# First tile of the routed experts: loaded at the end of latent attention, and copied ahead of the splits of weights

## The chip, the cores and the metric

The kernel runs on one core of a Trainium2 chip. The metric is the device time of one execution in microseconds (us), the median over several executions.

## The reference

Two layers are computed one behind the other on four sequences of 256 tokens with 256 channels (1024 tokens):

```
xn = layernorm(x)
x  = x + latent_attention(xn) + experts(xn)      # layer 0
xn = layernorm(x)
x  = x + attention(xn) + ternary_ffn(xn)         # layer 1
```

The change lies between the two halves of layer 0. The latent attention has 16 heads (queries from a latent of 192, keys and values from one of 64, rotary parts of 64). The experts are a mixture: each token goes to 2 of 8 experts, and each expert computes

```
f1 = rows @ w1[e]                  # 256 -> 1024
g, u = split(f1)                   # 512 and 512
out = (silu(g) * u) @ w2[e]        # 512 -> 256
```

for its rows, scaled and added per token. A shared expert of width 1024 is added for all tokens. Everything here is in 32-bit floats.

## The kernel before

The program is a row of stages, each a block in which the five engines run their own instruction lists and wait for each other by semaphores: `first_projection`, `latent_attention`, `routed_experts`, `shared_expert`, then the second layer. At the end of a block all engines meet. Products of 32-bit precision are made of three matmuls (`three`, L184 to L186): a tensor is split into a high part, a rounded copy made by ScalarE, and a low part, the remainder that VectorE or GpSimd (the engine POOL of the profile) takes by a subtraction.

**Sorting of rows.** While the latent attention runs, GpSimd scatters the normalized tokens by indirect DMAs (L891, 16 of them) into `expert_rows` in HBM (`L.xs`), where each expert has its own tiles of 128 rows; there are 23 tiles. `L.scattered` counts their landing.

**Latent attention** (L489 to L893). The work is 64 units (8 pairs of heads by 4 sequences by 2 heads), one a step, software-pipelined over scores, softmax, turn, context and output. SP's list (L554 to L578) feeds the rotary swaps and loads packed weights and the w1 of experts 0 to 5; its last entries are the loads of w1 of experts 6 and 7. GpSimd's last entries are the last scatters. The last steps of the pipeline, from step 64 on, have only the tail of softmax, context and output, on TensorE, ScalarE and VectorE. The halves of w1 of experts 0 and 1 are split during this stage (`EARLY` = 2).

**Routed experts** (L1060 to L1297). For each tile i of the 23: `xg` is loaded (L1122), TensorE turns it by two transposes (`turn_x`, L1153), ScalarE copies the high part (`turned_x`, L1219), VectorE takes the low part (L1258), TensorE projects it (`up`, L1160, twice: gate half and up half, each 2 x 3 matmuls of 512 columns), ScalarE applies silu (L1224), VectorE gates (L1272), TensorE turns the result (`turn_a`, L1173; copies at L1229 and L1262) and projects it down with w2 (`down`, L1180). w2 is loaded a tile (L1126) and split by ScalarE (L1214) and GpSimd (L1295). VectorE copies the product to `y` (L1267), and SP stores it (L1146).

The engines' lists are written out by the loop over `STEPS`, from -1 to 26. At step s, TensorE's list has the turn of tile s + 1 first, then the gate half of tile s, the turn of a of tile s - 1, the up half of tile s and the down projection of tile s - 2. ScalarE's and VectorE's lists have, at steps -1 to 4, the split of one expert's w1 in two halves (`split_w1`, L1209 and L1254, for experts 2 to 7), the first half ahead of the copy of tile s + 1, the second at the step's end. Step -1 so has: half split of expert 2, copy of tile 0, other half. On SP, the loop over i from -2 loads tile i + 2 at each round; from the third load on it waits until the tile two before has been turned. The first entry of SP's list is a wait for all 16 scatters (L1118).

Beside this, a planned row of steps (`Ternary`, L899 to L1057) prepares ternary weights of the second layer: SP loads pieces (L978), ScalarE takes magnitude and sign (L985, L986), and VectorE, GpSimd, TensorE and ScalarE work on them at steps given by `tern.plan`.

Of the kernel before, what the change touches and what calls it, by code (L numbers as in the profile page):

```python
# [21 lines left out]
P = 128  # L22
B, S, D = 4, 256, 256
T = B * S
NT = T // P
# [10 lines left out]
TILES = 2 * T // P + E - 1  # L36
# [49 lines left out]
class Layers:  # L86
# [16 lines left out]
    def sem(self, name, ctx=None):  # L103

        sem = self.nc.alloc_semaphore(name)
        if ctx:
            ctx.callback(self.spent.append, sem)
        return sem
# [380 lines left out]
def latent_attention(L):  # L489
# [4 lines left out]
    with ExitStack() as ctx:  # L494
# [28 lines left out]
        sem = lambda name: L.sem(name, ctx)  # L523
# [28 lines left out]
        with nc.Block() as block:  # L552

            @block.sync  # L554
            def _(sp):
                def load_w1(e):
                    sp.dma_start(L.raw1[:, e], L.dram["w1"][e].rearrange("(k p) n -> p k n", p=P)).then_inc(
                        L.raw_landed[e], 16)
# [18 lines left out]
                for e in range(E - SPARE, E):  # L577
                    load_w1(e)  # L578

            @block.tensor  # L580
            def _(pe):
                def aux(n):
# [477 lines left out]
def routed_experts(L, tern):  # L1060
# [2 lines left out]
    nc = L.nc  # L1063
    IDENT = L.ident[:]
    with ExitStack() as ctx:
        xg = [L.sb(f"xg{i}", [P, D], ctx=ctx) for i in range(2)]
        xgh = [L.sb(f"xgh{i}", [P, KD, P], F32R, ctx=ctx) for i in range(2)]
        xgl = [L.sb(f"xgl{i}", [P, KD, P], F32R, ctx=ctx) for i in range(2)]
        raw2 = [L.sb(f"raw2{i}", [P, JI, D], ctx=ctx) for i in range(3)]
# [11 lines left out]
        ta_ps = L.ps("ta_ps", [P, JI, P], ctx=ctx)  # L1081
        d_ps = L.ps("rd_ps", [P, D], ctx=ctx)
        sem = lambda name: L.sem(name, ctx)
        x_landed = [sem("xg_landed0"), sem("xg_landed1")]
        w2_landed = [sem(f"raw2_landed{i}") for i in range(3)]
        x_turned, x_hi, x_lo = sem("x_turned"), sem("x_hi"), sem("x_lo")
        w1_hi, w1_lo, w2_hi, w2_lo = sem("rw1_hi"), sem("rw1_lo"), sem("rw2_hi"), sem("rw2_lo")
# [4 lines left out]
        def wait(eng, s, v):  # L1092
            if v > 0:
                eng.wait_ge(s, v)
# [6 lines left out]
        live = lambda i: 0 <= i < TILES  # L1101
# [5 lines left out]
        with nc.Block() as block:  # L1107

            @block.sync
            def _(sp):  # L1110
                def shared(dst, src, e):
                    sp.dma_start(dst[e][:], L.dram[src][E + e].rearrange("(k p) n -> p k n", p=P)).then_inc(
                        L.shared_landed[e], 16)

                def reload(i, x):
                    sp.dma_start(x[:].bitcast(F32), L.spill[i]).then_inc(L.reloaded, 16)

                sp.wait_ge(L.scattered, 16 * 2 * NT)  # L1118
                for i in range(-2, TILES + 3):
                    if i + 2 < TILES:  # L1120
                        wait(sp, x_turned, i + 1)
                        sp.dma_start(xg[i % 2][:], L.xs[(i + 2) * P:(i + 3) * P, :]).then_inc(x_landed[i % 2], 16)  # L1122
                    if 0 <= i < TILES:
                        wait(sp, down_done, i - 2)
                        w2 = L.dram["w2"][bass.ds(expert(sp, i), 1)].rearrange("e (k p) n -> p (e k) n", p=P)
                        sp.dma_start(raw2[i % 3][:], w2).then_inc(w2_landed[i % 3], 16)  # L1126

                    if i == T // P + 1:
                        sp.wait_ge(u_done, T // P)
                        shared(L.shared1, "w1", 0)  # L1130
                        reload(0, L.XTh)
                    if i == 2 * T // P + 1:
                        sp.wait_ge(u_done, 2 * T // P)
                        shared(L.shared1, "w1", 1)
                        reload(1, L.XTl)
                    if i == 2 * T // P + 3:
                        sp.wait_ge(u_done, 2 * T // P + 2)
                        for e in range(ES):
                            shared(L.shared2, "w2", e)
                    if i == 2 * T // P + 4:  # L1140
                        sp.wait_ge(u_done, 2 * T // P + 3)
                        sp.dma_start(L.w_qkv[:], L.dram["w_qkv"].rearrange("j (k p) n -> p j k n", p=P)).then_inc(
                            L.qkv_landed, 16)
                    if i >= 3:
                        sp.wait_ge(y_ready, i - 2)
                        sp.dma_start(L.ys[(i - 3) * P:(i - 2) * P, :], y[:]).then_inc(L.y_stored, 16)  # L1146
                    if 0 <= i < TILES:
                        for n in tern.loads(i):
                            tern.load(sp, n)
# [54 lines left out]
            @block.scalar  # L1204
            def _(act):
                def split_w1(e, h):
                    act.wait_ge(L.raw_landed[e], 16)
                    m = slice(h * INTER, (h + 1) * INTER)
                    nc.scalar.copy(L.w1h[:, e, :, m], L.raw1[:, e, :, m]).then_inc(w1_hi, 1)  # L1209

                def split_w2(i):
                    act.wait_ge(w2_landed[i % 3], 16 * (i // 3 + 1))
                    wait(act, down_done, i - 1)
                    nc.scalar.copy(w2h[i % 2][:], raw2[i % 3][:]).then_inc(w2_hi, 1)  # L1214

                def turned_x(i):
                    act.wait_ge(x_turned, i + 1)
                    wait(act, u_done, i - 1)
                    nc.scalar.copy(xgh[i % 2][:], tx_ps[:]).then_inc(x_hi, 1)  # L1219

                def silu(i):
                    act.wait_ge(g_done, i + 1)
                    wait(act, a_turned, i - 1)
                    nc.scalar.activation(af[i % 2][:], g_ps[i % 2][:], ACT.Silu).then_inc(silued, 1)  # L1224

                def turned_a(i):
                    act.wait_ge(a_turned, i + 1)
                    wait(act, down_done, i - 1)
                    nc.scalar.copy(ath[i % 2][:], ta_ps[:]).then_inc(a_hi, 1)  # L1229

                for s in STEPS:
                    if splits(s):
                        split_w1(s + 1 + EARLY, 0)
                    if live(s - 1):
                        split_w2(s - 1)
                    if live(s + 1):
                        turned_x(s + 1)
                    if live(s):
                        silu(s)
                    if live(s - 1):  # L1240
                        turned_a(s - 1)
                    if splits(s):
                        split_w1(s + 1 + EARLY, 1)
                    for m in plan(s)["sign"]:
                        tern.sign(act, m)
                    for m in plan(s)["place"]:
                        tern.place(act, m)

            @block.vector
            def _(dve):  # L1250
                def split_w1(e, h):
                    dve.wait_ge(w1_hi, 2 * (e - EARLY) + h + 1)
                    m = slice(h * INTER, (h + 1) * INTER)
                    nc.vector.tensor_sub(L.w1l[:, e, :, m], L.raw1[:, e, :, m], L.w1h[:, e, :, m]).then_inc(w1_lo, 1)  # L1254

                def turned_x(i):
                    dve.wait_ge(x_hi, i + 1)
                    nc.vector.tensor_sub(xgl[i % 2][:], tx_ps[:], xgh[i % 2][:]).then_inc(x_lo, 1)  # L1258

                def turned_a(i):  # L1260
                    dve.wait_ge(a_hi, i + 1)
                    nc.vector.tensor_sub(atl[i % 2][:], ta_ps[:], ath[i % 2][:]).then_inc(a_lo, 1)  # L1262

                def result(i):
                    dve.wait_ge(down_done, i + 1)
                    wait(dve, L.y_stored, 16 * i)
                    nc.vector.tensor_copy(y[:], d_ps[:]).then_inc(y_ready, 1)  # L1267

                def gate(i):
                    dve.wait_ge(silued, i + 1)  # L1270
                    dve.wait_ge(u_done, i + 1)
                    nc.vector.tensor_mul(af[i % 2][:], u_ps[i % 2][:], af[i % 2][:]).then_inc(gated, 1)  # L1272

                tern.identity(dve)
                for s in STEPS:
                    if splits(s):
                        split_w1(s + 1 + EARLY, 0)
                    if live(s - 3):
                        result(s - 3)
                    if live(s + 1):  # L1280
                        turned_x(s + 1)
                    if live(s - 1):
                        turned_a(s - 1)
                    if live(s):
                        gate(s)
                    if splits(s):
                        split_w1(s + 1 + EARLY, 1)
                    for k in plan(s)["dve"]:
                        tern.dve_step(dve, k)
# [815 lines left out]
def build(nc, dram):  # L2105
    with ExitStack() as ctx:
        L = Layers(nc, ctx, dram)
# [12 lines left out]
        L.spilled, L.reloaded = L.sem("xt_spilled"), L.sem("xt_reloaded")  # L2120
        L.raw_landed = [L.sem(f"raw_landed{e}") for e in range(E)]

        W1, W2 = KD * 2 * INTER, JI * D
        L.raw1 = L.sb("raw1", [P, E, KD, 2 * INTER])
        L.large = nc.sbuf_base - 4 * E * W1
# [124 lines left out]
```

## Time and profile before

| | us |
|---|---|
| median of 3 executions | 692.32 |
| lowest and highest | 690.33, 695.11 |
| the profiled execution's own time | 691.36 |
| its span, first to last instruction | 689.6 |

The profile is that of one execution. Times in its rows are us from the start of the span, where a line says ns they are nanoseconds. PE is TensorE's matmuls, PEld its weight loads, DVE is VectorE, ACT ScalarE, POOL GpSimd, SPq the queue of DMAs that SP issues, PEq TensorE's sequencer. L1122 is line 1122 of the kernel before. A row's bracket gives how long the engine sat idle ahead of the instruction and what ended that; "issue" means that nothing the profile shows was waited for. x2 at a row's end means two instructions merged into one row, with their common length. The mean granted TensorE clock of the whole span is 0.956 of full speed; 1.0 is 2.4 GHz, 0.5 is 1.2 GHz.

### The profile page before, as it was taken

How to read it: one execution, taken by the hardware profiler on the slowest of the kernel's cores; microseconds unless marked ns; L12 is line 12 of the kernel's file. 1: busy time of each engine (PE TensorE's matmuls, PEld its weight loads, DVE VectorE, ACT ScalarE, POOL GpSimd, SP SyncE). 2: the span in 40 equal slices, each digit the busy share in tenths (PEclk: the TensorE clock that was granted, in tenths of full speed). 3: DMA queues.
4: the chain of work that ended last, by engine and by line, in shares of the span. 5: the costliest groups of instructions: out<-in, count | busy, mean ns of one | idle time of the engine just before them, and what ended most of it. 6: DMA issues, size and time to landing. Idle time of an engine off the chain costs nothing. (4 is left out here: it accounts for less than half of the span.)

```text
span 689.6 us, 13182 instructions
## 1 busy us (share of the span) xinstructions
PE 583.2 (85%) x3766; PEld 517.7 (75%) x3766; DVE 497.3 (72%) x1549; ACT 446.5 (65%) x1240; POOL 360.7 (52%) x309
## 2 busy tenths in 40 slices
PE   3676799999999997489979897889948998889896
PEld 3655688888888887368868776678845897789886
DVE  5665878778768776487546544998755655899996
ACT  2625688787888888495545553633233863899995
POOL 0305245464655552044657756555347786775753
PEclk9868999999999999799999999999989999999999
DMA  9133223322342013145754773110108990034000
GB/s 296 69 137 126 66 93 89 135 77 93 102 129 89 28 28 146 53 147 168 237 192 156 278 253 108 39 30 24 32 1 272 121 154 19 1 47 63 17 17 17
DMA packets 45878, 71.56 MB, mean 104 GB/s; under 512 B 4336, under 2 KB 34928, under 8 KB 45296
## 3 DMA queue, kind: packets, MB, share of 16 engines
q1 hardware_dynamic: 44272, 66.53, 33.7%
q0 software_dynamic: 1536, 4.20, 1.9%
q8 instruction: 32, 0.52, 0.3%
q14 instruction: 38, 0.31, 0.2%
HBM read 51.04 MB, written 15.47 MB: 96 GB/s over the span
## 5 line engine op out<-in xcount | busy, mean ns | idle before, releaser
L1295 POOL TENSOR_TENSOR rw2l<-raw,rw2h 128x1024 fp32r<-128x1024 f32 x23 | 57.0, 2478 | 80.4 <-ACT rw2h L1214 80.4
L1856 POOL TENSOR_TENSOR pn<-ex,rs 128x384 f32<-128x384 f32 x64 | 52.8, 827 | 37.9 <-DVE rs L1791 37.8
L873 POOL TENSOR_TENSOR qt<-qt,bt 64x512 f32<-64x512 f32 x32 | 41.3, 1290 | 53.0 <-DMA bt<-st 51.6
L876 POOL TENSOR_TENSOR ql<-qt,qh 128x512 fp32r<-128x512 f32 x32 | 41.1, 1286 | 48.3 <-ACT qh L823 48.3
L184 PE MATMUL o_ps<-wvh,cxh 128*128 128x256 f32 x128 | 40.6, 318 | 21.0 <-DVE cxl L707 20.8
L1214 ACT CAST rw2h<-raw 128x1024 fp32r<-128x1024 f32 x23 | 24.2, 1050 | 36.6 <-PE rd_ps L186 24.7
L184 PEld LDWEIGHTS o_ps<-wvh,cxh 128*128 128x128 f32 x128 | 24.2, 189 | 29.6 <-DVE cxl L707 29.6
L712 DVE TENSOR_TENSOR ptl<-t_ps,pth 128x384 fp32r<-128x384 f32 x64 | 35.6, 557 | 11.7 <-ACT pth L788 9.8
L1741 ACT ACTIVATE ex<-sm,nm 128x256 f32<-128x256 f32 x64 | 33.0, 516 | 11.2 <-DVE nm L1786 10.8
L1679 PE MATMUL t_ps<-ident,pn 128*128 128x128 f32 x192 | 32.8, 280 | 8.9 <-DVE ptl L1796 8.0
L772 ACT ACTIVATE sm<-sm,least 128x128 f32<-128x128 f32 x64 | 25.7, 401 | 20.8 <-DVE least L688 20.4
L1796 DVE TENSOR_TENSOR ptl<-t_ps,pth 128x384 fp32r<-128x384 f32 x64 | 35.5, 555 | 1.4 <-ACT pth L1750 1.1
L186 PE MATMUL o_ps<-wvh,cxl 128*128 128x256 f32 x128 | 36.5, 285 | 0.0
L185 PE MATMUL o_ps<-wvl,cxh 128*128 128x256 f32 x128 | 36.3, 284 | 0.0
L184 PE MATMUL rd_ps<-rw2h,ath 128*128 128x256 f32 x92 | 26.7, 290 | 10.9 <-DVE y L1267 9.5
L1693 PE MATMUL c_ps<-pth,vz 128*128 128x256 f32 (+1 forms) x128 | 34.6, 292 | 0.0
L695 DVE RECIPROCAL rs<-sums 128x2 f32<-128x2 f32 x64 | 10.1, 158 | 33.3 <-ACT sm L774 33.3
L1404 ACT ACTIVATE sg<-g_ps 128x512 f32<-128x512 f32 x16 | 9.6, 598 | 37.6 <-PE g_ps L186 37.5
L788 ACT CAST pth<-t_ps 128x384 fp32r<-128x384 f32 x64 | 29.6, 462 | 6.6 <-PE t_ps L636 6.6
L636 PE MATMUL t_ps<-ident,pn 128*128 128x128 f32 x192 | 32.4, 278 | 1.3 <-ACT pn L782 1.2
L1750 ACT CAST pth<-t_ps 128x384 fp32r<-128x384 f32 x64 | 30.8, 481 | 3.3 <-PE t_ps L1679 1.2
L782 ACT ACTIVATE pn<-sm,rs 128x256 f32<-128x256 f32 x64 | 31.9, 498 | 0.0
(334 smaller groups left out, 2491.6 us busy)
## 6 DMA issues: line engine op xcount, KB each, us to landing
raw<-in_w SPq DMA_DIRECT2D x23, 512.0 KB, 3.8
raw<-in_w SPq DMA_DIRECT2D x8, 1024.0 KB, 5.1
pk<-in_pairs SPq DMA_DIRECT2D x8, 832.0 KB, 4.7
bt<-st SPq DMA_DIRECT2D x64, 64.0 KB, 2.0
qs<-heads SPq DMA_DIRECT2D x6, 512.0 KB, 16.7
kz<-heads SPq DMA_DIRECT2D x24, 128.0 KB, 11.3
expert_rows<-zero SPq DMA_DIRECT2D x1, 2944.0 KB, 15.4
xg<-expert_rows SPq DMA_DIRECT2D x23, 128.0 KB, 2.9
```

What stands on the lines that cost most here:

```text
L184: nc.tensor.matmul(out, wh, xh, start=start, stop=False, skip_group_check=True)
L185: nc.tensor.matmul(out, wh, xl, start=False, stop=False, skip_group_check=True)
L186: return nc.tensor.matmul(out, wl, xh, start=False, stop=stop, skip_group_check=True)
L712: nc.vector.tensor_sub(ptl[u % 2][:], t_ps[u % 2][:, 0:3 * P], pth[u % 2][:]).then_inc(pt_lo, 1)
L873: nc.gpsimd.tensor_add(qt[a % 2][rows, :], qt[a % 2][rows, :], bt[b % 2][rows, :]).then_inc(q_added, 1)
L876: nc.gpsimd.tensor_sub(ql[p % 2][:, j, c * CH:(c + 1) * CH], qt[a % 2][:], qh[p % 2][:, j, c * CH:(c + 1) * CH]).then_inc(q_lo, 1)
L1295: nc.gpsimd.tensor_sub(w2l[i % 3][:], raw2[i % 3][:], w2h[i % 2][:]).then_inc(w2_lo, 1)
L1679: mm = nc.tensor.transpose(t_ps[u % 2][:, i * P:(i + 1) * P], pn[u % 3][:, part * P:(part + 1) * P], L.ident[:])
L1693: mm = nc.tensor.matmul(c_ps[g % 2][:, k * P:S], v, part[u % 3][:, k * S:S + k * P], start=(h % 4 == 0 and k == 0 and i == 0), stop=(h % 4 ...
L1741: nc.scalar.activation(ex[i][:, 0:S], sm[u % 2][:, 0:S], ACT.Exp, bias=nm[i][:, 0:1], accum_out=sums[i][:, 0:1])
L1796: nc.vector.tensor_sub(ptl[u % 3][:], t_ps[u % 2][:, 0:LIVE], pth[u % 3][:]).then_inc(pt_lo, 1)
L1856: nc.gpsimd.tensor_mul(pn[u % 3][:].rearrange("p (i c) -> p i c", c=P), ex[u % 4][:, 0:LIVE].rearrange("p (i c) -> p i c", c=P), rs[u % 4] ...
```

## The change

- The buffer `xg0` and its semaphore move out of the routed experts into the program's lasting ones, so that it can be written during the attention. It takes 1 KB of each partition for the rest of the program.
- SP's list in the latent attention ends with a wait for all scatters and the load of tile 0. The routed experts' list on SP loses both and begins with the load of tile 1.
- ScalarE copies the high part of tile 0, and VectorE its low part, as the first entry of their lists in the routed experts, ahead of both half splits of expert 2 (VectorE's also ahead of the small copy `tern.identity`). The copy of tile 1 stays at step 0, behind the first half split of expert 3. TensorE's list is unchanged.

```diff
@@ latent_attention, sync
                 for e in range(E - SPARE, E):
                     load_w1(e)
 
+                sp.wait_ge(L.scattered, 16 * 2 * NT)
+                sp.dma_start(L.xg0[:], L.xs[0:P, :]).then_inc(L.xg0_landed, 16)
+
@@ routed_experts
-        xg = [L.sb(f"xg{i}", [P, D], ctx=ctx) for i in range(2)]
+        xg = [L.xg0, L.sb("xg1", [P, D], ctx=ctx)]
...
-        x_landed = [sem("xg_landed0"), sem("xg_landed1")]
+        x_landed = [L.xg0_landed, sem("xg_landed1")]
@@ routed_experts, sync
-                sp.wait_ge(L.scattered, 16 * 2 * NT)
-                for i in range(-2, TILES + 3):
+                for i in range(-1, TILES + 3):
                     if i + 2 < TILES:
                         wait(sp, x_turned, i + 1)
                         sp.dma_start(xg[i % 2][:], L.xs[(i + 2) * P:(i + 3) * P, :]).then_inc(x_landed[i % 2], 16)
@@ routed_experts, scalar
+                turned_x(0)
                 for s in STEPS:
                     if splits(s):
                         split_w1(s + 1 + EARLY, 0)
                     if live(s - 1):
                         split_w2(s - 1)
-                    if live(s + 1):
+                    if live(s) and live(s + 1):
                         turned_x(s + 1)
@@ routed_experts, vector
+                turned_x(0)
                 tern.identity(dve)
                 for s in STEPS:
                     if splits(s):
                         split_w1(s + 1 + EARLY, 0)
                     if live(s - 3):
                         result(s - 3)
-                    if live(s + 1):
+                    if live(s) and live(s + 1):
                         turned_x(s + 1)
@@ build
+        L.xg0, L.xg0_landed = L.sb("xg0", [P, D]), L.sem("xg0_landed")
```

## Rows read from the trace of the kernel before

**Rows 1.** The page's first line: the span.
```profile
span 689.6 us, 13182 instructions
```

**Rows 2.** Waits, 283.5 to 299.5 us: us in total, times, longest.
```profile
PE tx_ps L1157 <- DMA xg<-expert_rows: 4.6, 1, 4.6
...
DVE raf L1272 <- PE ru_ps L186: 3.0, 1, 3.0
...
ACT raf L1224 <- PE rg_ps L186: 1.1, 1, 1.1
```

**Rows 3.** Timeline, 285 to 294 us: start, length (us), engine, line; idle before.
```profile
285.39 0.82 SPq L1122 DMA_DIRECT2D xg<-expert_rows  x2
...
285.41 1.04 ACT L1209 CAST w1h_all<-raw 128x1024 fp32r<-128x1024 f32 x1 [3.34 <-PEq L114]
...
288.13 0.69 PE L1157 MATMUL tx_ps<-ident,xg 128*128 128x128 f32 x2 [4.57 <-DMA xg<-expert_rows]
288.86 0.37 ACT L1219 CAST xgh<-tx_ps 128x256 fp32r<-128x256 f32 x1 [2.40 <-PE tx_ps L1157]
289.12 2.00 ACT L1209 CAST w1h_all<-raw 128x1024 fp32r<-128x1024 f32 x2
289.26 0.42 DVE L1258 TENSOR_TENSOR xgl<-tx_ps,xgh 128x256 fp32r<-128x256 f32 x1 [1.55 <-ACT xgh L1219]
...
289.83 0.66 PE L1157 MATMUL tx_ps<-ident,xg 128*128 128x128 f32 x2 [1.01 <-DVE xgl L1258]
...
290.82 0.79 PE L184 MATMUL rg_ps<-w1h_all,xgh 128*128 x1 [0.33 <-issue]
...
291.41 1.28 ACT L1224 ACT_TABLE_LOAD   x1
...
293.54 0.63 PE L184 MATMUL ru_ps<-w1h_all,xgh 128*128 x1
...
293.78 0.60 ACT L1224 ACTIVATE raf<-rg_ps 128x512 f32<-128x512 f32 x1 [1.08 <-PE rg_ps L186]
```

**Rows 4.** Transfers issued by L1122, 284 to 287 us: from issue to landing.
```profile
DMA to landing us min/median/max: 2.6/2.7/2.7
```

**Rows 5.** The same for all 23 loads of tiles.
```profile
DMA to landing us min/median/max: 1.9/2.9/7.6
```

**Rows 6.** Timeline of VectorE, 295 to 300 us.
```profile
295.91 0.69 DVE L1272 TENSOR_TENSOR raf<-ru_ps,raf 128x512 f32<-128x512 f32 x1 [3.00 <-PE ru_ps L186]
...
298.78 0.42 DVE L1258 TENSOR_TENSOR xgl<-tx_ps,xgh 128x256 fp32r<-128x256 f32 x1
299.52 0.69 DVE L1262 TENSOR_TENSOR atl<-ta_ps,ath 128x512 fp32r<-128x512 f32 x1 [0.32 <-ACT ath L1229]
```

**Rows 7.** Windows: us, busy of PE, PEld, DVE, ACT, POOL, granted clock, DMA share, GB/s.
```profile
290.80:294.00 3.20, 3.18 (x8) 2.51 (x9) 2.10 (x3) 2.10 (x4) 0.00 (x0) 0.50 0.77 264
...
295.00:296.00 1.00, 1.00 (x7) 0.83 (x6) 0.09 (x1) 1.00 (x3) 0.00 (x0) 0.97 1.05 348
```

**Rows 8.** The last scatters (issue, landing), and SP's own longest wait.
```profile
L891 POOL DMA_INDIRECT expert_rows<-xn,rows x3: 960/962/985, 259.6 to 262.1; - x3
...
DMA to landing us min/median/max: 5.7/6.2/6.3
...
SPq L552 <- PEq L552: 24.0, 1, 24.0
```

**Rows 9.** Timelines, 302 to 310 us: splits of w1 (DVE) and of w2 (POOL).
```profile
302.12 1.21 DVE L1254 TENSOR_TENSOR w1l_all<-raw,w1h_all 128x1024 fp32r<-128x1024 f32 x1
...
302.40 3.20 POOL L1295 TENSOR_TENSOR rw2l<-raw,rw2h 128x1024 fp32r<-128x1024 f32 x1 [1.29 <-ACT rw2h L1214]
...
306.50 2.45 POOL L1295 TENSOR_TENSOR rw2l<-raw,rw2h 128x1024 fp32r<-128x1024 f32 x1 [0.89 <-ACT rw2h L1214]
306.61 3.42 DVE L1254 TENSOR_TENSOR w1l_all<-raw,w1h_all 128x1024 fp32r<-128x1024 f32 x1
```

## The prediction, made before the changed kernel was run

> **What bounds the kernel now.** The span is 689.6 us [rows 1], and 691.36 us is this execution's own time, so 1.76 us lie around the span and the change touches none of them. The three timings shown have a median of 692.32 us and run from 690.33 to 695.11. A measurement of this kernel can hardly tell a difference under 1% (6.9 us) from no change.
>
> I read the waits around the seam between latent attention and routed experts first, then the engines in order of time there, then the landing of the transfers, then the granted clock, and last the first steps of the routed experts, to see who carries a shift on. The waits [rows 2] show TensorE idle for 4.6 us until a DMA has brought rows of tile 0. After that come two waits for TensorE: 1.1 us of ScalarE for the first gate product and 3.0 us of VectorE for the up product. So across the seam TensorE is late and the others wait for it.
>
> In order of time [rows 3]: SP issues the loads of tiles 0 and 1 at 285.39, when ScalarE begins its first split of w1 (285.41). TensorE turns tile 0 at 288.13, ScalarE copies it at 288.86, VectorE takes the remainder at 289.26, TensorE turns tile 1 at 289.83 and starts the first projection at 290.82. Its gate half releases silu(0) at 293.78.
>
> **The load of tile 0.** It moves to the end of SP's queue in the latent attention, behind a wait for all scatters. The last three scatters are issued by 262.1 and land 5.7 to 6.3 us later, by 268.4 at most; SP has nothing to do then and waits 24.0 us for the end of the block [rows 8]. Nothing is queued behind the new wait. The load itself lands at worst 7.6 us after its issue [rows 5], by 276.1, over 9 us ahead of 285.4. The DMA adds nothing to the attention's path: cost 0. If that cover were gone, the block would end late by whatever SP lacks; it has over 9 us in hand.
>
> **Turning tile 0.** TensorE can turn it when the block starts, about 285.45 as on SP and ScalarE. From the start of this turn to that of the next, the link through ScalarE and VectorE takes 289.83 - 288.13 = 1.70 us [rows 3]. It ends at 287.15. Both copies now stand ahead of the splits of w1, so no split is in their way. The removed wait is 4.6 us, but not 4.6 us of gain.
>
> **What is late next.** TensorE's queue holds the turn of tile 1 ahead of the projection of tile 0, and tile 1 is still loaded in the new block. Its load is now the first there, at 285.39, in the place of tile 0's, which with its neighbour took 2.6 to 2.7 us from issue to landing [rows 4] and released TensorE at 288.13. So tile 1 is turned at 288.13 and not at 289.83, with 0.98 us of slack for the link of tile 0. The projection follows 290.82 - 289.83 = 0.99 us behind that turn, at 289.12. The gain at this point is 1.70 us. From below it is bounded by a landing at the median of all 23 tiles, 2.9 us, some 0.25 later: gain 1.45. From above by the shortest landing, 1.9 us [rows 5]: the turn is then at 287.4 and the gain 2.4. I take 1.70, the row in the same place.
>
> The Trainium skill, "DMA: Bandwidth & Descriptors", section "Anatomy of one DMA — SWDGE (gpsimd) path", puts a DMA at about 2.0 us fixed plus bytes over 436 GB/s. For 128 KB that is 2.3 us as an estimate by this page, and the gain would be 2.1 us by it; the trace has 2.6 to 2.7 for SP's transfers here, and the sum above goes by the trace.
>
> **ScalarE.** It no longer splits in the shadow of the transfer. It copies tile 0 from about 286.2 (0.37), makes three half splits (1.04, and 2.00 for two [rows 3]) until 289.6, copies tile 1 (0.4), loads its table (1.28) and is free at 291.3. silu(0) needs it at 293.78 - 1.70 = 292.08. Slack 0.8 us, so the reordered splits cost 0. From silu(0) on it is busy without a pause for several steps, so it carries the 1.70 us on.
>
> **VectorE.** The identity copy and three remainder splits are behind tile 0's remainder and done before 292; expert 2's weights are first needed two tiles later. Its gate(0) waits for the up half. Six matmuls take 293.54 - 290.82 = 2.72 us [rows 3] at 1.2 GHz, the level granted there (0.50); the clock was at 0.97 only after 295 [rows 7]. If all twelve are slow, the up half ends near 289.12 + 5.44 = 294.6, against 295.91: VectorE gains only 1.3 us here. It then needs 298.78 - 295.91 = 2.87 us to the remainder of tile 2, and 0.42 for it, which ends at 297.89. The next, the remainder of a, waits for ScalarE; it was at 299.52 after 0.32 of idling [rows 6], and is now wanted at 297.82. So VectorE is back in step with ScalarE within 0.07 us, and keeps 1.63 to 1.70.
>
> **Further on.** Everything after depends on this chain, the loads of w2 and of later tiles included (SP issues those of the first step earlier, since tile 0 is turned earlier). I find no wait on an absolute time behind it: w1 of the last experts was loaded during attention. A shift stays a shift until the end.
>
> Sum: 691.36 - 1.70 = 689.7 us against this execution. Its time and the three timings together have a median of 691.84 (between 691.36 and 692.32); less 1.70 that is 690.1 us, my forecast.
>
> **Rivals.**
>
> *The order of VectorE and GpSimd turns in its favour.* A half split of w1 normally takes 1.21 us on VectorE. The one that starts at 306.61 takes 3.42, while GpSimd's split of w2 begins at 306.50 for 2.45: it looks as if VectorE had stood still until GpSimd was done (308.95, and 1.21 to 310.03 but for 0.13). The reverse is at 302.12: VectorE starts first and takes 1.21, GpSimd starts at 302.40 and takes 3.20 [rows 9]. The price is 3.42 - 1.21 = 2.2 us, the margin at 306.6 is 0.11 us. VectorE has no idle time on either side there, so if it comes first, the time would be 690.1 - 2.2 = 687.9. For: the small margin. Against: both engines hang on ScalarE's chain, and in the sum above their distance moves by 0.07 at most, in the direction that leaves the order as it is.
>
> The Trainium skill, "SBUF — State Buffer", section "SBUF: two separate sides", says that VectorE with two SBUF inputs and GpSimd take turns at one pair of ports, whoever starts first holding it for its whole instruction. The trace agrees at both places (3.42 and 3.20 us); the rule makes this rival and the next one possible.
>
> *The order turns against it: slower.* If VectorE falls behind ScalarE by 0.28 us or more beyond before, GpSimd is first in the pair at 302.12 and 302.40, or VectorE's split is caught in a later pair, and one split more goes from 1.21 to 3.42. That is 2.2 us on a full VectorE, against 1.70 won: 0.5 slower than the 691.84, 692.3. For: VectorE gains less at gate(0) (1.3) than ScalarE (1.70), and the slack that absorbs it was only 0.32. Against: 0.07 is left by the sum where 0.28 is needed. A slow clock until after the second tile's projections would do the same.
>
> *The gain is given back.* TensorE's turn of tile 1 waits as long as before because its landing is later, or a transfer in the later steps sets the pace again: 691.8. For: landings vary from 1.9 to 7.6 us. Against: no DMA is awaited on TensorE after 288.13 there [rows 2].
>
> *It does not do what it says.* If tile 0 were not there at the block's start, or TensorE began a us later than the others, the slack of 0.98 would be used up: 691 to 691.8.
>
> **Chances.** Forecast (about 690.1, 689.2 to 690.9) 0.50; favourable turn, or a sooner clock or landing, 687.9 to 689, 0.17; gain given back 0.18; slower 0.12; not done as said 0.03. The range must also take the scatter of a median of few executions, which in the times of before is -1.5 and +3.3 about 691.84; from 687.2 to 692.9 I hold all five cases with that. All cases lie within 1%: same 0.96, faster 0.03 (several collisions gone at once), slower 0.01.
>
> **What would show it.** A load of tile 0 issued near 268.5 and landed long before 285. TensorE turning tile 0 within 0.3 us of the block's start, idle again for about 2 us until tile 1's DMA (the new wait, about 1.9 in place of 4.6), the projection about 3.7 us after the block's start where it was 5.4. silu(0) 1.7 us earlier against the block's start. w1 splits with one of 3.4 us among twelve. A step is wrong if the projection starts only 5 us after the block's start, if silu(0) waits for ScalarE's splits, or if two splits of w1 are over 3 us. The whole is wrong if the attention's last steps are longer, or if the result is past 693 or under 687.

## The result, and the profile after

| | before | changed |
|---|---|---|
| median of 22 executions, us | 692.29 | 689.14 |
| lowest and highest | 688.85, 697.44 | 685.99, 693.48 |
| profiled execution: own time | 691.36 | 685.99 |
| its span | 689.6 | 684.2 |

The ratio of the times is 0.995, 95% interval 0.9928 to 0.9972: some 3.4 us faster, between 1.9 and 5.0. The forecast was 1.7 us and 690.1. The profiled execution is the fastest of its 22, so its 5.4 us are not the change's usual gain. Ratios and intervals, here and below, leave out one execution of 944 us and one of 1112 us, in a slower state, which the medians still count. Times are compared below from the start of the routed block: 285.39 before [rows 3], 285.60 after. Each figure from a trace is that of one execution. Over the profiles of this study that start itself lies anywhere from 283.7 to 287.0 with the same attention, and the rest of the span behind the last `y` takes 268.2 to 271.7 us; in a whole time both mix with what is looked for.

The seam in the timeline of the changed kernel (columns as in [rows 3]; L1159 turns, L1221 is ScalarE's copy, L1211 its split of w1, L1226 silu, L1275 the gate):

```profile
268.15 0.34 SPq L581 DMA_DIRECT2D xg<-expert_rows  x1
...
285.60 0.34 SPq L1124 DMA_DIRECT2D xg<-expert_rows  x1
...
285.65 0.66 PE L1159 MATMUL tx_ps<-ident,xg 128*128 128x128 f32 x2 [1.88 <-PEq L114]
...
286.34 0.37 ACT L1221 CAST xgh<-tx_ps 128x256 fp32r<-128x256 f32 x1 [4.06 <-PE tx_ps L1159]
286.61 2.94 ACT L1211 CAST w1h_all<-raw 128x1024 fp32r<-128x1024 f32 x3
...
287.95 0.69 PE L1159 MATMUL tx_ps<-ident,xg 128*128 128x128 f32 x2 [1.65 <-DMA xg<-expert_rows]
288.92 0.79 PE L184 MATMUL rg_ps<-w1h_all,xgh 128*128 x1 [0.27 <-issue]
...
289.84 1.28 ACT L1226 ACT_TABLE_LOAD   x1
...
291.88 0.60 ACT L1226 ACTIVATE raf<-rg_ps 128x512 f32<-128x512 f32 x1 [0.75 <-PE rg_ps L186]
...
293.64 0.69 DVE L1275 TENSOR_TENSOR raf<-ru_ps,raf 128x512 f32<-128x512 f32 x1 [2.12 <-PE ru_ps L186]
```

Read it beside [rows 3]. Tile 0 is loaded 17 us ahead. The block still starts 1.8 us after the attention's last product, as before, so the added load delays nothing there. TensorE turns tile 0 as the block starts. Its wait for a DMA is still there, 1.65 us for tile 1 in place of 4.57 for tile 0. The projection starts 3.32 us after the block's start (5.43 before) and silu(0) comes at 6.28 (8.39). ScalarE had its table 0.75 us before it was needed.

The last row is the surprise. The gate (VectorE's product of silu(0) and the up half) comes 1.76 us after silu(0), where it was 295.91 - 293.78 = 2.13 [rows 3, 6]. It needs the up half, and that needs the clock. The windows of the changed kernel (columns as in [rows 7], the clock is the third number from the end):

```profile
290.80:292.00 1.20, 1.20 (x4) 0.98 (x3) 0.72 (x2) 0.45 (x2) 0.00 (x0) 0.50 1.03 349
292.00:293.00 1.00, 1.00 (x5) 0.80 (x4) 0.00 (x0) 1.00 (x2) 0.00 (x0) 0.82 1.07 360
293.00:294.00 1.00, 1.00 (x7) 0.81 (x6) 0.36 (x1) 1.00 (x3) 0.00 (x0) 1.00 1.00 322
```

The clock is back at 2.4 GHz at about 292.4 (0.82 is 0.36 us at 0.5 and the rest at 1.0), 3.4 us after the projection began. Before, it came back at about 295.1, 4.3 us after. So the last four matmuls of the up half are fast, where it was the last two before (they start at 295.17 and 295.40), and VectorE follows ScalarE more closely. The critical pair then turns, in the timelines of the two engines (L1257 is VectorE's split of w1, L1299 GpSimd's of w2):

```profile
302.91 1.62 DVE L1257 TENSOR_TENSOR w1l_all<-raw,w1h_all 128x1024 fp32r<-128x1024 f32 x1
...
304.45 1.21 DVE L1257 TENSOR_TENSOR w1l_all<-raw,w1h_all 128x1024 fp32r<-128x1024 f32 x1
...
304.59 3.35 POOL L1299 TENSOR_TENSOR rw2l<-raw,rw2h 128x1024 fp32r<-128x1024 f32 x1 [1.15 <-ACT rw2h L1216]
...
305.59 0.41 DVE L1270 COPY y<-rd_ps 128x256 f32<-128x256 f32 x1
```

GpSimd was first by 0.11 us [rows 9] and is now second by 0.14. The split takes 1.21 and not 3.42 us, GpSimd's 3.35 and not 2.45. Counted from silu(0), GpSimd starts at 12.7 in both kernels; it is VectorE that moved, from 12.83 to 12.57. The first `y` follows silu(0) by 13.7 us where it was 16.2.

### The profile page after: what moved, and what is told of

The parts are those of the page before. It is cut to its first block and busy times, and to the rows that moved or that the text cites. A ratio compares the mean times of both kernels' runs of the same rounds, so it can differ in the third digit from the quotient of the medians.

```text
span 684.2 us, 13182 instructions
## 1 busy us (share of the span) xinstructions
PE 585.6 (86%) x3766; PEld 521.1 (76%) x3766; DVE 495.4 (72%) x1549; ACT 445.7 (65%) x1240; POOL 361.8 (53%) x309
## 5 line engine op out<-in xcount | busy, mean ns | idle before, releaser
L1299 POOL TENSOR_TENSOR rw2l<-raw,rw2h 128x1024 fp32r<-128x1024 f32 x23 | 57.5, 2502 | 74.1 <-ACT rw2h L1216 74.1
L876 POOL TENSOR_TENSOR qt<-qt,bt 64x512 f32<-64x512 f32 x32 | 41.4, 1293 | 53.3 <-DMA bt<-st 51.9
```

The costliest lines, as they stand in the source:

```text
L876: nc.gpsimd.tensor_add(qt[a % 2][rows, :], qt[a % 2][rows, :], bt[b % 2][rows, :]).then_inc(q_added, 1)
L1299: nc.gpsimd.tensor_sub(w2l[i % 3][:], raw2[i % 3][:], w2h[i % 2][:]).then_inc(w2_lo, 1)
```

## The experiments

Theory S: the seam gives what the landing of tile 1 allows. Theory O: some 2.5 us more hang on whether VectorE or GpSimd is first. Theory C: that order is decided by how long after silu(0) the gate comes, and this by the clock during the up half. The rival to C: the order is chance. All diffs are against the kernel named.

**The load alone** (changed kernel, in the lists of both ScalarE and VectorE):

```diff
-                turned_x(0)
                 for s in STEPS:
...
-                    if live(s) and live(s + 1):
+                    if live(s + 1):
                         turned_x(s + 1)
```

> The early load of tile 0 alone; its copies stay behind the first half split of w1 of expert 2, as before. Theory S (the seam's gain is set by the landing of tile 1's load, and the order of the copies adds nothing): ScalarE's copy of tile 0 comes about 0.4 us later (it is behind a split of 1.04 us), tile 1 is still turned at its landing, and the projection starts 3.3 to 3.7 us after the block's start, as in the changed kernel (3.3) and not 5.4 as before. Time as the changed kernel, 2 to 3.5 us under the kernel before. Rival (the copies ahead of the splits are needed): projection only 0.5 us or more later than in the changed kernel, gain under 1.5 us.

Median 689.78 us, ratio to before 0.9946 (0.991 to 0.9981). The timeline:

```profile
285.38 1.04 ACT L1211 CAST w1h_all<-raw 128x1024 fp32r<-128x1024 f32 x1 [3.34 <-PEq L114]
...
285.41 0.66 PE L1159 MATMUL tx_ps<-ident,xg 128*128 128x128 f32 x2 [1.88 <-PEq L114]
...
286.33 0.37 ACT L1221 CAST xgh<-tx_ps 128x256 fp32r<-128x256 f32 x1
...
288.16 0.66 PE L1159 MATMUL tx_ps<-ident,xg 128*128 128x128 f32 x2 [2.09 <-DVE xgl L1260]
```

The copy behind the split comes 0.92 us after TensorE's turn began (0.69 in the changed kernel), and VectorE is done at 288.01; tile 1 is turned at 288.16, 2.80 us after the block's start. The row puts the wait down to VectorE, and rightly: tile 1 landed 2.4 us after its issue at 285.36, by 287.8, so this time the link of tile 0 is the later of the two by some 0.3 us. The projection starts at 3.79, 0.47 later than in the changed kernel, between what the two theories said. So theory S was too simple: the copies ahead of the splits are worth some 0.4 us once the load is early. Up to the projection the load alone gives 1.6 of the 2.1 us. Its whole time can't be told from the changed kernel's.

**The order alone** (kernel before, the same edit the other way round).

> The reordered copies alone; tile 0 is loaded in the block as before. Theory S: the projection starts 5.4 us after the block's start as before, ScalarE idles until the copy of tile 0 and then has three half splits ahead of the copy of tile 1, so its table load ends about 1 us later than before, near the end of the gate half: silu(0) 0 to 0.5 us later than before. Time within 1 us of the kernel before. Rival (the order gives part of the gain): silu(0) earlier by 0.5 us or more, time 1 us or more under before.

Median 692.51, ratio 1.0009 (0.9974 to 1.0044). ScalarE's copies and table in its timeline:

```profile
287.00 0.37 ACT L1219 CAST xgh<-tx_ps 128x256 fp32r<-128x256 f32 x1 [6.62 <-PE tx_ps L1157]
...
290.11 0.37 ACT L1219 CAST xgh<-tx_ps 128x256 fp32r<-128x256 f32 x1
290.50 1.28 ACT L1224 ACT_TABLE_LOAD   x1
291.92 0.60 ACT L1224 ACTIVATE raf<-rg_ps 128x512 f32<-128x512 f32 x1
```

silu(0) is 8.23 us after the block's start (283.69), within what the kernel before shows (8.39, and 8.1 in a second profile): no gain, and the table is ready 0.14 us before silu(0). Alone the reordering has spent ScalarE's slack and won nothing. One split of w1 took 3.41 us.

**VectorE first in the third pair** (kernel before):

```diff
                     pool.wait_ge(w2_hi, i + 1)
+                    if i == 2:
+                        pool.wait_ge(w1_lo, 9)
```

> The kernel before, with one wait added: GpSimd's third split of w2 waits until VectorE has done its ninth half split of w1, the one that took 3.42 us. Theory O (about 2.2 us hang on who comes first in this pair, and in most executions of the kernel before it is GpSimd): this split takes 1.2 to 1.3 us, the first copy of y comes 2 us earlier against the block's start (22.3 to 22.6 in place of 24.6), and the time is 1.5 to 2.2 us under before. Rival 1 (the order is as often right as wrong in the kernel before): gain of 1 us or less in the whole, though the split is short here. Rival 2 (the time is given back within the stage, as y's stores or w2's loads set the pace): the first y is earlier by 2 us, but the sixth to tenth are not.

Median 694.2, ratio 1.002 (0.9988 to 1.0051). The first `y` came 22.3 us after the block's start, as expected, but the second at 29.3 and not earlier than before (28.7). The timeline shows where the 2.2 us went:

```profile
310.42 2.45 POOL L1297 TENSOR_TENSOR rw2l<-raw,rw2h 128x1024 fp32r<-128x1024 f32 x1 [0.89 <-ACT rw2h L1214]
310.54 3.41 DVE L1254 TENSOR_TENSOR w1l_all<-raw,w1h_all 128x1024 fp32r<-128x1024 f32 x1
```

GpSimd is first by 0.12 us again, two splits further on, and the same 3.41 us stand there. The forecast of the time, 1.5 to 2.2 us less, missed. The outcome is what the rivals forecast (no gain in the whole, and the sixth `y` at 48.3 where it was 46.9), but not for their reasons: the stall moved. Curing this one pair was worth nothing in the whole.

**GpSimd first in that pair** (changed kernel):

```diff
                     dve.wait_ge(w1_hi, 2 * (e - EARLY) + h + 1)
+                    if (e, h) == (6, 0):
+                        dve.wait_ge(w2_lo, 3)
```

> The changed kernel, with the order of this pair turned back: VectorE's ninth half split of w1 waits until GpSimd has done its third split of w2. Theory O: the first copy of y comes 1.5 to 2.3 us later against the block's start than in the changed kernel (22.0 in place of 20.0), and the time is 1.5 to 2.2 us above the changed kernel, some 1 to 2 us under before: only the seam's 1.9 is left. Rival 1 (the order is as often wrong in the changed kernel as before): the whole time within 1 us of the changed kernel's.

Median 693.36, ratio 1.0006 (0.9969 to 1.0043): some 3.9 us over the changed kernel, about twice what was expected, though both intervals together allow 1 to 7 (an estimate). Its own interval allows at most 2.1 us under the kernel before, so the seam's gain can't be seen in it. The first `y` is at 22.58, 2.6 later, where 1.5 to 2.3 was expected; the fifth is at 41.0 against 37.1, the last at 135.6 against 130.3 and 132.2 in the changed kernel's two profiles with the good order. So the forced order costs 2.6 us up to the first `y`. The remainder of the loss comes behind it; what makes it was not taken apart.

**Both tiles early** (changed kernel; tile 1 into a buffer over `q0l`, which nobody reads by then):

```diff
                 sp.dma_start(L.xg0[:], L.xs[0:P, :]).then_inc(L.xg0_landed, 16)
+                sp.dma_start(L.x1[:], L.xs[P:2 * P, :]).then_inc(L.x1_landed, 16)
...
-                for i in range(-1, TILES + 3):
+                for i in range(0, TILES + 3):
```

> The changed kernel, with the first two tiles loaded in the attention's last steps (tile 1 into a buffer of its own over a dead one). Theory S (the seam's new limit is the landing of tile 1, 1.65 us of idle TensorE): tile 1 is turned 1.7 us after tile 0, the projection starts 2.6 to 2.8 us after the block's start in place of 3.3; silu(0) is 5.6 to 5.8 after it in place of 6.3, if ScalarE's table (ready at 5.5) is not late. Time 0.3 to 1 us under the changed kernel. Rival (the landing was hidden by something else just as late, such as ScalarE's splits): silu(0) within 0.2 us of the changed kernel's 6.3.

Median 689.16, ratio 0.9968 (0.9934 to 1.0002). The timeline:

```profile
285.92 0.66 PE L1164 MATMUL tx_ps<-ident,xg 128*128 128x128 f32 x2 [1.88 <-PEq L114]
...
287.60 0.66 PE L1164 MATMUL tx_ps<-ident,x 128*128 128x128 f32 x2 [1.01 <-DVE xgl L1266]
...
288.59 0.79 PE L184 MATMUL rg_ps<-w1h_all,xgh 128*128 x1 [0.33 <-issue]
...
290.12 1.28 ACT L1231 ACT_TABLE_LOAD   x1
...
291.55 0.60 ACT L1231 ACTIVATE raf<-rg_ps 128x512 f32<-128x512 f32 x1
```

The DMA wait is gone, the turns are 1.68 us apart (the link of 1.70 of the prediction), and the projection starts 2.7 us after the block's start. silu(0) comes at 5.7, 0.6 earlier than in the changed kernel, directly behind the table (291.40): the limit has passed from the landing to ScalarE. Theory S holds here step by step, and the first `y`, 19.4 us after the block's start, is 0.6 earlier too; the total can't tell 0.6 us from nothing.

**Clock kept up** (kernel before, at the end of the attention's TensorE list and the head of the routed experts'; and the same in the changed kernel, with 10 matmuls ahead of the turn of tile 1). The products are read by nobody:

```diff
+                pe.wait_ge(scaled, 4 * PAIRS)
+                for _ in range(12):
+                    nc.tensor.matmul(x_ps[0][:, 0:P], L.ident[:], L.ident[:], start=True, stop=True,
+                                     skip_group_check=True)
...
                 for s in STEPS:
+                    if s == -1:
+                        for _ in range(16):
+                            nc.tensor.matmul(d_ps[:, 0:P], IDENT, IDENT, start=True, stop=True,
+                                             skip_group_check=True)
```

> The kernel before, with small matmuls of the identity that nobody reads: 12 behind TensorE's last product of the attention, and 16 ahead of the turn of tile 0, in time in which TensorE idles. Nothing of the seam's transfers changes. Theory C (the order of VectorE and GpSimd in the first steps is set by how long after silu(0) the gate comes, and that by the clock during the up half): the clock stays at 1.0 or is back before the projection, the gate comes 1.5 us or less after silu(0) in place of 2.1, no half split of w1 takes over 3 us, and the first y comes 20 to 22 us after the block's start in place of 24.6. Time 2.5 to 4 us under the kernel before. Rival (the order is chance, or is set by something in the seam's transfers): gate 1.5 us or less after silu(0), and one split still over 3 us.

> The changed kernel with the same 12 small matmuls behind the attention's last product, and 10 between the turns of tiles 0 and 1. Theory C: order as in the changed kernel's profile (no split over 3 us), every time; silu(0) bound by ScalarE's table, 5.5 to 5.8 us after the block's start in place of 6.3; first y 19 to 19.7 in place of 20.0. Time 0.5 to 1.5 us under the changed kernel, as those of its executions in which the order was bad are gone. Rival (the clock of the first projection does not matter, as the engines behind it are the bound): first y within 0.2 us of 20.0, time as the changed kernel.

Before with the small matmuls: median 694.55, ratio 1.0012 (0.9983 to 1.0041). Timeline and window:

```profile
283.34 2.84 PE L679 MATMUL x_ps<-ident 128*128 128x128 f32 x24
...
287.25 4.42 SPq L1126 DMA_DIRECT2D xg<-expert_rows  x3
287.30 3.81 PE L1196 MATMUL rd_ps<-ident 128*128 128x128 f32 x32 [1.12 <-PEq L114]
...
295.21 0.60 ACT L1232 ACTIVATE raf<-rg_ps 128x512 f32<-128x512 f32 x1
...
296.50 0.69 DVE L1280 TENSOR_TENSOR raf<-ru_ps,raf 128x512 f32<-128x512 f32 x1 [1.09 <-PE ru_ps L186]
```

```profile
284.00:291.00 7.00, 5.88 (x53) 5.72 (x52) 1.68 (x3) 1.04 (x1) 0.00 (x0) 1.00 0.14 39
```

The filling was not free: 16 matmuls are 32 instructions and 3.81 us, and the ones behind the attention end at 286.18, so that the block starts 3.75 us after the attention's last product where it was 1.83, and the projection 6.08 us after that where it was 5.42. That is 2.6 us of cost. But it tells the theories apart: with the loads of tiles 0 and 1 at the block's start as before and the clock at 1.0 throughout, the gate comes 1.29 us after silu(0) and no split of w1 takes over 1.62 us. (Not all else is equal: tile 0 is turned 0.95 us later by the filling, and with it the next loads are issued later, and silu(0) waits there for ScalarE's table, ready at 295.20.) The first `y` is at 23.1 (24.6 before). In the changed kernel (median 689.81, ratio 0.9934, 0.9904 to 0.9963) the order is good too, with silu(0) at 5.6 and the first `y` at 19.3, and the block starts as late. Theory C holds against its rival in both profiles, one of each kernel. The forecast of the time missed in the kernel before: 2.5 to 4 us less was expected, and no change is shown. In the changed kernel the 0.5 to 1.5 us expected can't be told from nothing. As a way to save time the filling returns what it costs.

**VectorE first in all four pairs** (kernel before):

```diff
                     pool.wait_ge(w2_hi, i + 1)
+                    if i < 4:
+                        pool.wait_ge(w1_lo, 2 * i + 5)
```

> The kernel before, with GpSimd's first four splits of w2 each held back until VectorE has done both half splits of w1 of that step. With only the third held back, the stall of 3.4 us went to VectorE's split two further on. Theory O: with all held back no split of w1 is over 2 us, the second y comes 26.8 to 27.5 us after the block's start (28.7 before, 29.3 with one held back), and the time is 1 to 2 us under before. Rival (GpSimd's own lateness costs as much, through the down projections that wait for its part): no split over 2 us, but the fifth y is not earlier than before (41.5).

Median 692.24, ratio 0.9985 (0.9957 to 1.0013). The largest split is 2.19 us, the first `y` is at 22.7 (24.6 before), the second at 27.4 (28.7), the fifth at 39.6 (41.4), the last at 133.4 (135.6). Inside this one profile theory O's 2 us are there; the time is not shown to change, and 1 to 2 us were expected.

**Both kernels again, unchanged.**

> The kernel before once more, for one more look at the order of the engines. Theory C (clock late in the up half, gate 2.1 us or more after silu(0), bad order): gate 2.1 to 2.4 us after silu(0), one split of w1 over 3 us, first y 16 us or more after silu(0). Rival (the order is chance in this kernel too): gate as late, but no split over 3 us, or gate under 2.0.

> The changed kernel once more. Theory C: the projection starts 3.2 to 3.6 us after the block's start. Where the gate comes 1.8 us or less after silu(0), no split of w1 is over 3 us and the first y comes 13.7 us after silu(0); where it comes 2.05 or more after, one split is over 3 us and the first y comes 16 us after. Rival (the changed kernel has the good order whatever the clock does): good order with a gate 2.1 or more after silu(0).

> The changed kernel a third time, with the same two cases. If both of these looks and the first have the good order, most of the changed kernel's executions have it, and the order gives more of the median's 3.2 us than the seam's 1.9 leaves; if one of them has the bad one, the median is a mixture.

Single times 697.39, 690.89 and 687.38 us. The second profile of the changed kernel has the bad order, in its timeline:

```profile
292.48 0.60 ACT L1226 ACTIVATE raf<-rg_ps 128x512 f32<-128x512 f32 x1 [1.00 <-PE rg_ps L186]
...
295.12 0.69 DVE L1275 TENSOR_TENSOR raf<-ru_ps,raf 128x512 f32<-128x512 f32 x1 [3.24 <-PE ru_ps L186]
...
301.11 2.57 POOL L1299 TENSOR_TENSOR rw2l<-raw,rw2h 128x1024 fp32r<-128x1024 f32 x1 [0.79 <-ACT rw2h L1216]
301.33 3.43 DVE L1257 TENSOR_TENSOR w1l_all<-raw,w1h_all 128x1024 fp32r<-128x1024 f32 x1
```

and its windows show what theory C asks for, a clock that comes back only when the up half is over:

```profile
294.00:295.00 1.00, 1.00 (x4) 0.70 (x3) 0.00 (x0) 1.00 (x4) 0.00 (x0) 0.50 0.30 99
295.10:296.00 0.90, 0.90 (x6) 0.77 (x5) 0.88 (x2) 0.90 (x2) 0.00 (x0) 1.00 0.00 1
```

All profiles but one in which nothing forced the order, from their timelines and the busy time of the twelve splits, in us:

| | silu(0) after block's start | gate after silu(0) | 12 splits of w1, busy | first y after silu(0) |
|---|---|---|---|---|
| before | 8.4 | 2.13 | 17.3 | 16.2 |
| before again | 8.1 | 2.64 | 18.7 | 17.6 |
| order alone | 8.2 | 2.32 | 17.4 | 16.4 |
| changed | 6.3 | 1.76 | 15.1 | 13.7 |
| changed again | 6.5 | 2.64 | 18.6 | 17.6 |
| changed, third | 6.4 | 1.55 | 15.2 | 13.7 |
| load alone | 6.7 | 1.47 | 15.3 | 13.7 |
| both tiles early | 5.7 | 1.70 | 15.2 | 13.7 |
| changed, clock kept up | 5.6 | 1.47 | 15.2 | 13.7 |

The last two columns follow the second, whichever kernel it is. (The one left out, before with the clock kept up, has 1.29 and 15.3, but 15.2 in the last column: ScalarE waited 1.4 us there for a piece of the ternary weights, whose load was issued 2.0 us ahead of silu(0) where it was 3.1 before.) With a gate under 1.8 us the order is good, from 2.1 on it is bad, and at 2.64 it costs 3.9 us.

How the gate does it can be read from the starts of the splits. GpSimd's second split of w2 starts 8.6 us after silu(0) in all nine. VectorE's seventh split of w1, which meets it, starts 8.1 us after silu(0) in the five with the good order, 8.3 at a gate of 2.13, 8.5 at 2.32 and 8.9 at 2.64, where GpSimd is first already in this pair (301.11 and 301.33 above). So GpSimd keeps its place behind ScalarE, and a late gate pushes VectorE alone.

**Both tiles early and VectorE first in all four pairs.**

> Both tiles loaded early, and GpSimd's first four splits of w2 held back behind VectorE's of w1: the seam's second gain and the order made sure. Theories S and O together: projection 2.7 us after the block's start, first y 18.8 to 19.5, no split over 2 us, time 1 to 2 us under the changed kernel (ratio to before 0.992 to 0.994). Rival (the order was good already, and the added waits only delay GpSimd): time as with both tiles alone, ratio 0.995 to 0.998.

Median 689.0, ratio 0.9926 (0.9897 to 0.9955). silu(0) is at 5.7, the largest split 2.19 us, and the first `y` follows silu(0) by 14.3 us: the price of certainty is 0.6 us against the good order and the gain 1.9 to 3.3 against the bad. Its first `y` so comes 20.0 us after the block's start, no earlier than in the changed kernel's first profile, where 18.8 to 19.5 was expected, and its last at 134.3 (this profile is the slowest of its six executions). It has the lowest ratio of all, but its interval holds the changed kernel's 0.995, so it is not shown to beat it.

## Why the prediction was right, and what it missed

The time lies in the range, 687.2 to 692.9, and the change has the forecast's sign. But the forecast gain of 1.70 us lies below the measured one's interval, 1.9 to 5.0. That the time fell in the range says little for the sum: the range was made wide for scatter, and one step of the sum failed.

- **What bounds the seam**: right. The removed wait of 4.6 us gave 2.1 in this profile and 1.8 over the profiles (silu(0) at 8.2 without the early load, at 6.4 in the three of the changed kernel); 1.70 was forecast.
- **The load of tile 0 costs nothing**: right. Issued at 268.15, landed 1.9 us later.
- **What is late next**: right. TensorE waits for tile 1. The size was off by 0.4: it landed in 2.3 us, not 2.7. The changed kernel's other two profiles have 2.6 and 2.4, the one with the load alone 2.4. Tile 1's load is now the only one there at first, but that is not shown to be the cause: tile 0's, with its neighbour, took 2.4 to 2.5 us in the other four profiles with the seam of before, so the 2.7 of [rows 4] was a long one. The fit in the Trainium skill, "DMA: Bandwidth & Descriptors", section "Anatomy of one DMA — SWDGE (gpsimd) path", gave an estimate of 2.3; it is made for GpSimd's transfers, and these loads of SP took 2.3 to 2.7 in the profiles named.
- **ScalarE's splits cost nothing**: right, with 0.75 us of slack (0.8 forecast).
- **VectorE keeps in step**: this step failed. The prediction took the whole up half as slow, made the gate's gain 1.3 us, smaller than ScalarE's 1.70, and concluded that the order of VectorE and GpSimd stays. Measured, the gate gained 2.5 us against the block's start (10.5 to 8.0), more than silu(0)'s 2.1, since the clock came back with four matmuls of the up half still to run. "All twelve slow" was a bound and was used as the value; even in the kernel before the last two were fast (and twelve at 1.2 GHz take 5.28 us, not 5.44, in the changed kernel's second profile). The step held VectorE to be in step with ScalarE within 0.07 us, on the side that leaves the order; it came 0.26 us nearer, and the margin was 0.11.
- **Further on, a shift stays a shift**: wrong in consequence. The stage behind has places where two engines meet within 0.1 to 0.3 us, and a change of 0.25 us in their distance (0.11 behind to 0.14 ahead) moved the first `y` by 2.5.

The order was the first rival, with the right price (2.2 us; 2.5 measured) and too small a chance (0.17). Its "for" was the margin of 0.11 us; what it lacked was the question what sets that margin. The answer lay in [rows 3, 6, 7]: gate minus silu(0), and the clock between.

So the gain of 3.4 us (1.9 to 5.0) is best explained by two parts: 1.8 us from the seam, and the good order coming more often. Without the early load, none of five profiles with a clock left alone had the gate under 2.1 us after silu(0) (two of them with the later order forced). With it five of seven had it under 1.9, those with both tiles early among them. From the last column, the three profiles of the changed kernel average 15.0 and the three unforced ones of before's seam 16.7, so this part is about 1.7 us. Sum 3.5. The last `y`, from the block's start, says the same: 136.2 us in the mean of those three before, 132.3 in the three of the changed kernel, 3.9 less. With so few profiles both are only rough; they are consistent with the ratio, and not more. How often each kernel has the good order was not measured. Why an earlier start of TensorE brings the clock back sooner against the projection, in most profiles and not in all, stays open. The Trainium skill, "TensorE: Matmul & The Clock Gate", Part 1 ("The HAM clock gate"), says that the default state is the throttled one, that activity releases it, and that the moment differs from run to run. The traces agree that it differs: in the three profiles of the changed kernel the clock was back 3.4, 5.5 and 3.0 us after the projection's first matmul, over all with an idle seam 2.7 to 5.7.

## What to carry to other kernels

After taking a wait away, ask not only what is late next but which pairs of engines meet behind it, and by what margin: where two that hinder each other come within some tenths of a us, a gain of 2 us can bring 5 or none. Forcing the order at one such pair moved the stall to a later one here; forced over the whole stretch it kept every split at 2.2 us or less, though no gain over the same kernel without it was shown in the whole time. And where a term is taken from a bound (all matmuls slow), work the sum out for the other bound too before a step is called settled.

## What the runs showed of the hardware that was not expected

- VectorE's split of w1 (two inputs in SBUF) and GpSimd's split of w2 run one behind the other, to within 0.15 us: whoever starts first runs at full speed (1.21 and 2.4 us), the other stands still until it has finished (3.42 is about the other's rest of 2.3 and its own 1.2; 3.35 about 1.1 and 2.4). The Trainium skill, "SBUF — State Buffer", section "SBUF: two separate sides", says that the first to start holds the shared ports for its whole instruction. The trace agrees at every such pair shown here. A margin of 0.11 to 0.14 us decided 2.2 us.
- One kernel has several settled courses through a stage: first `y` 13.7, 16.2 to 16.4 or 17.6 us after silu(0), and 17.61 us to the hundredth in one profile of either kernel. Part of the scatter of whole times may be of this kind; that was not tested.
- A matmul of the 128x128 identity in 32-bit floats, meant as a short filler, was recorded as two instructions and cost 3.81 / 16 = 0.24 us at the full clock.
